# Context delivered by columns, the first tiles' row loads on ScalarE's queue, and the first cells' latents turned behind Q

**Profiler page.** One profiled execution on the slowest core, in us unless ns is written; L12 is line 12 of the kernel. 1 busy time (PEld: TensorE's weight loads), 2 busy tenths in 40 slices (PEclk: granted clock), 3 DMA queues, 4 the chain that ended last, 5 costly groups with the idle time before them and its releaser, 6 DMA issues.

```text
span 1617.1 us, 32374 instructions
## 1 busy us (share of the span) xinstructions
PE 1568.9 (97%) x9420; PEld 1386.4 (86%) x9420; DVE 1187.8 (73%) x2359; ACT 903.5 (56%) x3417; POOL 659.3 (41%) x613
## 2 busy tenths in 40 slices
PE   6989999999999999999999999999999988799998
PEld 6878888889888988888988888888888876688886
DVE  5667676767777787878777777787877855697764
ACT  4545555565656565555555555556555555454443
POOL 4444444454545454445444454444444543300000
PEclk9999999999999999999999999999999998999999
DMA  5465555555565555556655555556555565411111
GB/s 178 150 190 177 170 178 171 171 173 174 166 199 169 169 173 176 170 185 186 198 174 162 180 162 172 183 179 192 169 181 174 160 189 163 131 41 43 45 46 27
DMA packets 260311, 254.56 MB, mean 157 GB/s; under 512 B 31088, under 2 KB 178800, under 8 KB 260208
## 3 DMA queue, kind: packets, MB, share of 16 engines
q1 hardware_dynamic: 240768, 219.12, 45.1%
q10 hardware_dynamic: 19440, 34.15, 5.7%
HBM read 177.08 MB, written 76.09 MB: 157 GB/s over the span
## 4 chain that ended last, share of the span: by engine, by line
PE 88%; DVE 4%; DMA 2%; SPq 2%; issue 2%; ACT 1%; POOL 1%; DVEq 0%; ACTq 0%
PE ps_kv L1528 8%; PE ps_kv L1530 8%; PE ps_kv L1529 8%; PE ps_q L1530 7%; PE ps_q L1529 7%; PE ps_q L1528 7%; PE ps_y L1530 7%; PE ps_y L1528 7%; PE ps_y L1529 7%; PE ps_s L1574 7%; PE ps_o L1528 3%; PE ps_o L1529 3%; PE ps_o L1530 3%; PE ps_kv L1548 2%; PE ps_tq L1535 1%
## 5 line engine op out<-in xcount | busy, mean ns | idle before, releaser
L672 POOL TENSOR_TENSOR w_lo<-raw,w_hi 128x512 fp32r<-128x512 f32 x312 | 401.1, 1291 | 242.7 <-ACT w_hi L755 242.6
L667 POOL TENSOR_TENSOR ssq<-ssq,half 128x4 f32<-128x4 f32 x128 | 139.9, 1093 | 393.2 <-DVE ssq L998 393.2
L1528 PE MATMUL ps_kv<-w_hi,kvt_hi 128*128 128x256 f32 x1024 | 294.7, 288 | 2.0 <-DVE work L1024 2.0
L1530 PE MATMUL ps_kv<-w_hi,kvt_lo 128*128 128x256 f32 x1024 | 289.3, 283 | 0.0
L1529 PE MATMUL ps_kv<-w_lo,kvt_hi 128*128 128x256 f32 x1024 | 289.3, 283 | 0.0
L776 ACT ACTIVATE parts<-ps_o 128x512 fp32r<-128x512 f32 x128 | 76.4, 597 | 331.1 <-PE ps_o L1530 323.5
L800 ACT ACTIVATE ps_tp<-ps_s,nmax 128x128 f32<-128x128 f32 x512 | 173.5, 339 | 90.7 <-DVE nmax L1043 90.5
L1528 PE MATMUL ps_q<-w_hi,kvt_hi 128*128 128x512 f32 x512 | 212.6, 415 | 1.3 <-DVE kvt_lo L994 0.7
L1528 PE MATMUL ps_y<-w_hi,parts 128*128 128x512 f32 x512 | 205.5, 401 | 1.8 <-DVE y L1060 1.8
L1530 PE MATMUL ps_y<-w_hi,parts 128*128 128x512 f32 x512 | 203.7, 398 | 0.0
L1530 PE MATMUL ps_q<-w_hi,kvt_lo 128*128 128x512 f32 x512 | 202.6, 396 | 0.0
(11 more groups left out here) (338 smaller groups left out, 3470.7 us busy)
## 6 DMA issues: line engine op xcount, KB each, us to landing
raw<-in_L_xattn_Wq SPq DMA_DIRECT2D x128, 256.0 KB, 3.2
q_scratch<-work ACTq DMA_DIRECT2D x128, 256.0 KB, 2.4
work<-q_scratch SPq DMA_DIRECT2D x512, 64.0 KB, 2.2
raw<-in_L_xattn_Wo SPq DMA_DIRECT2D x128, 256.0 KB, 3.2
p_scratch<-work SPq DMA_DIRECT2D x128, 256.0 KB, 2.0
work<-p_scratch SPq DMA_DIRECT2D x512, 64.0 KB, 2.2
raw<-in_L_xattn_Wk SPq DMA_DIRECT2D x30, 256.0 KB, 3.0
raw<-in_L_xattn_Wv SPq DMA_DIRECT2D x30, 256.0 KB, 3.0
```

Of the source, the lines that this page charges most:

```text
L667: pow_ = lambda out, a, n: nc.gpsimd.tensor_tensor(out, a, half[:, 0:n], ALU.pow)
L672: nc.gpsimd.tensor_tensor(piece_home(w_lo, it, j), raw_piece(it, j), as_fp32(piece_home(w_hi, it, j)), ALU.subtract).then_inc(w_lo_set, 1)
L1528: mm(out, a_hi_, b_hi_, start=k == 0, stop=False)
L1530: last = mm(out, a_lo_, b_hi_, start=False, stop=k == n - 1)
```

**Starting point.**

| stretch (us) | PE busy (us) | what runs |
|---|---|---|
| whole span, 1617.1 | 1568.9 (97%) | DVE 73%, ACT 56%, POOL 41% |
| 0 to 20 | 10.71 | first loads, first cells |
| 20 to 40 | 16.25 | units 0 and 1 |
| 40 to 60 | 18.58 | units of iteration 0 |
| 200 to 300 | 100.00 | even units |
| 400 to 800, 800 to 1200 | 400.00, 400.00 | even units |
| 1200 to 1400 | 179.77 | last units, start of the expert stage |
| 1480 to 1520 | 40.00 | expert stage |
| 1560 to 1617 | 49.53 | last tiles |

**Computes.**

```python
def reference(x, ctx, g_xattn, g_ffn, Wq, Wk, Wv, Wo, q_norm_w, k_norm_w, gate_w, gate_b, w1, b1, w2, b2):
    x = x + tanh(g_xattn) * attention(layernorm(x), ctx)
    return x + tanh(g_ffn) * experts(layernorm(x))

def attention(latents, context):           # 32 heads of 128, 8 of them for K and V
    kv = concatenate([context, latents], axis=1)
    q = rms_norm(latents @ Wq) * q_norm_w  # per head
    k = rms_norm(kv @ Wk) * k_norm_w
    v = kv @ Wv
    return softmax(q @ k.T / sqrt(128)) @ v @ Wo    # each K/V head serves 4 Q heads

def experts(h):    # 3 experts: tanh, gelu, silu; a batch's two are chosen by the scores of its first row
    ratio = mean(abs(text rows)) / (mean(abs(vision rows)) + 1e-8)    # the first 19 rows are vision
    scores = softmax(concatenate([h, ratio]) @ gate_w + gate_b)
    return sum over the 2 chosen of top_score * (f(h @ w1 + b1) @ w2 + b2)
```

**Change tried.**

- The context is handed over by columns: the host lays each cell out with 128 features on the partitions (a change of order alone), so it is split straight from SBUF, and its TensorE transposes are gone, for the first four cells and for the twelve prepared later.
- The latents of cells 1 to 3 are turned after the Q products of units 0 to 2 (cell 1 after that of K as well); before, those of cells 2 and 3 were turned at the ends of units 0 and 1.
- The next rows are prepared from unit 2 of iteration 0 on, before from unit 4.
- The rows of the first three expert tiles are fetched from ScalarE's queue instead of SP's.
- Where attention ends and the expert stage begins the steps are in another order on all engines: `up(3)` and the last weighing of V stand before `down(0)`, the last output projection, `turn_h(2)` and `turn_act(2)` before `down(1)`, the loads of w2 are woven otherwise with the P transfers, and the adding of b2 comes after the sums of steps 0 to 2.

```diff
-    c_rows = ctx_rows.rearrange("b s d -> (b s) d").rearrange("(c p) d -> p c d", p=P)
+    c_cols = ctx_cols.rearrange("c p n -> p c n")
...
 
             if q == QUARTERS - 1:
                 return -UNITS
-            return CELLS if isinstance(it, int) and it == 0 else 0
+            return 2 if isinstance(it, int) and it == 0 else 0
...
-        first_bank = ((ps_y, ps_tp, ps_y, ps_y), (ps_tq, ps_s, ps_o, ps_o))
+        first_bank = (ps_tq, ps_s, ps_o, ps_o)
+
+        def first_cols(cell, src):
+
+            return by_chunk(first_bank[cell][:, :] if src else y[:, CELLS + cell, :], src)
...
             def load_x(it):
                 p = it + CELLS
-                sp.wait_ge(xn_set, p)
-                sp.wait_ge(ctx_t, p)
+                if not (isinstance(it, int) and it == 0):
+                    sp.wait_ge(xn_set, p)
+                    sp.wait_ge(ctx_lo, p)
                 sp.dma_start(xrow, row(x_rows, p)).then_inc(xrow_in, 16)
...
             def load_ctx(it):
                 p = it + CELLS
                 sp.wait_ge(xn_set, p + 1)
-                sp.dma_start(xrow, row(c_rows, p)).then_inc(crow_in, 16)
+                sp.dma_start(xrow, row(c_cols, p)).then_inc(crow_in, 16)
...
-            sp.dma_start(y[:, CELLS + 1, :], c_rows[:, 1, :]).then_inc(c_in[1], 16)
+            sp.dma_start(y[:, CELLS + 1, :], c_cols[:, 1, :]).then_inc(c_in[1], 16)
             for c in range(2, CELLS):
                 sp.dma_start(y[:, c, :], x_rows[:, c, :]).then_inc(x_in[c], 16)
-                sp.dma_start(y[:, CELLS + c, :], c_rows[:, c, :]).then_inc(c_in[c], 16)
+                sp.dma_start(y[:, CELLS + c, :], c_cols[:, c, :]).then_inc(c_in[c], 16)
...
             for s in range(UNITS):
                 unit_loads(0, s)
-                if s == 2:
+                if s == 1:
                     load_x(0)
                 if s >= CELLS:
                     load_y(1, s - CELLS)
+                if s == 4:
+                    load_ctx(0)
                 if s == 6:
-                    load_ctx(0)
+                    load_x(1)
...
-            load_x(1)
...
             for s in range(UNITS):
                 unit_loads(NIT - 1, s)
-                if s == 2:
-                    sp.wait_ge(tab_set, 1)
-                    sp.wait_ge(stat_out, 16)
-                if s in (2, 3):
-                    load_half(0, s - 2)
-                if s in (4, 6):
-                    load_tile(s // 2 - 1)
 
             def late_load(k):
                 if k < RING:
@@ -631,15 +632,16 @@
             late_load(0)
             get_q(N, 1)
             late_load(1)
-            put_p(N - 1, 0)
             late_load(2)
             late_load(3)
+            put_p(N - 1, 0)
+            late_load(4)
             get_p(N - 1, 0)
+            late_load(5)
             put_p(N, 1)
-            late_load(4)
-            late_load(5)
+            late_load(6)
             get_p(N, 1)
-            for k in range(6, LATE):
+            for k in range(7, LATE):
                 late_load(k)
             sp.wait_ge(pTlo_set, 1 + NUNIT)
             load_tile(3)
...
             def first_turned(cell, src):
-                turned, hi_set = ((ctx_t, ctx_hi), (lat_t, lat_hi))[src]
-                act_e.wait_ge(turned, cell + 1)
-                nc.scalar.activation(prep_dst(kvt_hi, 0, cell, src), bank_rows(first_bank[src][cell][:, :], src), ACT.Copy).then_inc(hi_set, 1)
+                hi_set = (ctx_hi, lat_hi)[src]
+                if src:
+                    act_e.wait_ge(lat_t, cell + 1)
+                else:
+                    act_e.wait_ge(c_in[cell], 16)
+                nc.scalar.activation(prep_dst(kvt_hi, 0, cell, src), first_cols(cell, src), ACT.Copy).then_inc(hi_set, 1)
...
@@ -827,8 +832,8 @@
                     q_part(i, q_bank)
                     if since(it, s, 3):
                         p_high(i - 3)
-                    if start and s == 0:
-                        first_turned(1, 1)
+                    if start and s < 3:
+                        first_turned(s + 1, 1)
                     if start and s in (1, 2):
                         first_turned(s + 1, 0)
...
@@ -847,15 +852,24 @@
                         k_part(k[0], k[2])
                     if start and s == 0:
                         first_turned(1, 0)
-                        first_turned(2, 1)
-                    if start and s == 1:
-                        first_turned(3, 1)
                     if not is_last(it):
                         put_q(i, s % 2)
                     if since(it, s, 3):
                         o_high(i - 3)
                     if is_last(it):
                         put_q(i, s % 2)
+                    if is_last(it) and s == 2:
+                        act_e.wait_ge(tab_set, 1)
+                        act_e.wait_ge(stat_out, 16)
+                    if is_last(it) and s in (2, 4, 6):
+                        load_first(s // 2 - 1)
+
+            def load_first(t):
+
+                half = P // NB
+                for b in range(NB):
+                    row = act_e.value_load(slot_t[0][0:1, NB * t + b:NB * t + b + 1], min_val=0, max_val=B - 1)
+                    act_e.dma_start(xt[t][b * half:(b + 1) * half, :], x2_dram[bass.ds(row * S, S), :]).then_inc(xt_in[t], 16)
...
-            functions(0)
             softmax(N - 2)
+            late_high(0)
             p_high(N - 3)
             h_high(1)
-            late_high(0)
-            o_high(N - 3)
-            softmax(N - 1)
             late_high(1)
             late_high(2)
-            a_high(0)
+            o_high(N - 3)
+            late_high(3)
+            softmax(N - 1)
             p_high(N - 2)
-            late_high(3)
+            functions(0)
+            o_high(N - 2)
             late_high(4)
             late_high(5)
-            o_high(N - 2)
-            functions(1)
+            a_high(0)
             late_high(6)
             p_high(N - 1)
             late_high(7)
+            functions(1)
             functions(2)
             o_high(N - 1)
             a_high(1)
             for k in range(8, LATE):
                 late_high(k)
-            for n in range(3, STEPS + 1):
+            h_high(2)
+            a_high(2)
+            functions(3)
+            for n in range(4, STEPS + 1):
                 if n % 2 and (n + 1) // 2 < NT:
                     h_high((n + 1) // 2)
...
             def rows_turned(p, dst_hi, dst_lo, src):
-                turned, hi_set, lo_set = ((ctx_t, ctx_hi, ctx_lo), (lat_t, lat_hi, lat_lo))[src]
-                dve.wait_ge(turned, p + 1)
-                V.tensor_scalar(dst_hi, bank_rows(ps_tq[:, :], src), 1.0, None, ALU.mult).then_inc(hi_set, 1)
+                hi_set, lo_set = ((ctx_hi, ctx_lo), (lat_hi, lat_lo))[src]
+                if src:
+                    dve.wait_ge(lat_t, p + 1)
+                else:
+                    dve.wait_ge(crow_in, (p - CELLS) * 16 + 16)
+                cols = by_chunk(ps_tq[:, :] if src else xrow, src)
+                V.tensor_scalar(dst_hi, cols, 1.0, None, ALU.mult).then_inc(hi_set, 1)
                 dve.wait_ge(hi_set, p + 1)
-                V.tensor_tensor(dst_lo, bank_rows(ps_tq[:, :], src), as_fp32(dst_hi), ALU.subtract).then_inc(lo_set, 1)
+                V.tensor_tensor(dst_lo, cols, as_fp32(dst_hi), ALU.subtract).then_inc(lo_set, 1)
 
...
-                    if start and s == 0:
-                        first_low(1, 1)
+                    if start and s < 3:
+                        first_low(s + 1, 1)
                     scale_q(i, q_bank)
                     turn_q(i, q_bank)
                     if start and s == 0:
@@ -1360,9 +1381,6 @@
                         step(0)
                     if start and s == 0:
                         first_low(1, 0)
-                        first_low(2, 1)
-                    if start and s == 1:
-                        first_low(3, 1)
                     if final and s == 5:
...
-            add_functions(0)
             normalise(N - 1)
             turn_p(N - 1)
-            a_low(0)
             p_low(N - 2)
             add_y(N - 3, CELLS + 1)
             dve.wait_ge(p_out, 16 * N)
             add_b1(1)
             o_low(N - 2)
+            add_functions(0)
             h_rows(2)
             add_b1(2)
+            a_low(0)
             p_low(N - 1)
+            add_y(N - 2, CELLS + 2)
             add_functions(1)
-            add_y(N - 2, CELLS + 2)
+            add_b1(3)
             o_low(N - 1)
             a_low(1)
+            add_functions(2)
+            h_low(2)
+            a_low(2)
             dve.wait_ge(b2_in, 16)
-            add_b2(0)
-            add_b2(1)
-            add_functions(2)
+            for n in range(4):
+                add_b2(n)
+            add_expert(0)
+            add_y(N - 1, CELLS + 3)
+            add_functions(3)
+            add_expert(1)
...
```

(97 more changed lines are left out.)

**Estimate beforehand.** TensorE was taken to set the pace in the middle (200 to 1200 us), with waits at start and end; 4.3 + 4.8 + 14 = 23 us takes 1620.3 to 1597 us, expected between 1587 and 1606.

**Effect.** The kernel now needs 1.4% less time.

The changed kernel takes 1597.05 us, the median of four runs (1596.41 to 1599.49), beside 1620.62 us for the kernel before (1619.8 to 1621.44): a ratio of 0.9857 with a 95% interval of 0.984 to 0.9874, or 23.6 us less.

What follows compares the result with a forecast made beforehand.

Steps and rivals of the forecast that it cites:

- The turns: Middle of the kernel: removing four context transposes frees TensorE's queue about 0.36 us per prepared cell, twelve cells, 4.3 us.
- The start: Kernel start: turning a later cell's rows behind the Q product covers TensorE's 3.7 us wait; with three context turns, about 4.8 us.
- The end: Kernel end: moved row loads and new order remove long TensorE waits; some return as shorter waits, so 14 us counted.
- four waits of 15.5 us: TensorE at the end: 4.9 us for Q, 3.0 before weighing V, 3.1 before first down product, 4.5 for an activation sum.
- some loss by the clock: At the end: the clock falls to 0.83 around the long waits, adding a few us that also come back.
- way to the other side: Six row loads hold ScalarE about 2 us each, softmax 12 us late, 9 us gained elsewhere: about 1624 us; slower 0.03.

**Why the prediction came true in its sum, and not in its parts.**

The main cause of the 23.6 us is threefold, and one number stands behind each. The order of the last steps is the largest: with it put back alone the kernel took 1607.0 us, against 1597.05. The place of the second row load in the sync queue comes next: with that one load back behind the broadcast loads the kernel took 1604.6 us. The removed turns of context give the third part, 4.4 us in the traces, 0.44 in each of ten iterations; no run put them back. Together they account for the 19.4 us between the two traces, within 0.2 us; the other 4.2 us lie in which executions were profiled. Below, the lead is the start of the same instruction before less after, and the end is the stretch from the scaling of Q of unit 122 to the second expert addition, 107.79 us before and 98.53 after.

**The turns (forecast 12 x 0.36 = 4.3 us): the mechanism was right, the price too low.** Between units 13 and 122, where TensorE is busy nearly throughout, the lead grew from 5.57 to 9.97 us. It grew by 0.44 us at one unit of each iteration, the one behind the turns that are gone (units 16 to 19 lead by 5.56 or 5.57 us, units 20 to 23 by 6.00 or 6.01), and not at all in the iterations that had none (9.97 at unit 92 as at unit 122). So work taken from a queue that never idles does show. But ten iterations made these 4.4 us: at 0.36 they would have made 3.6, and that 4.3 and 4.4 agree is luck. The product behind four turns is slower too: the next one starts 0.31 us after it (305.04 and 305.35 before), where without turns ahead of them the same two start 0.23 us apart, here first before, then after:

```profile
305.35 0.40 PE L1529 MATMUL ps_y<-w_lo,parts 128*128 128x512 f32 x1
```

```profile
309.14 0.39 PE L1551 MATMUL ps_y<-w_hi,parts 128*128 128x512 f32 x1
309.37 0.40 PE L1552 MATMUL ps_y<-w_lo,parts 128*128 128x512 f32 x1
```

**The start (forecast 4.8 us) was wrong.** The step that failed is that the time is won once unit 1's Q product covers the 3.7 us wait for the next cell's rows. TensorE did begin that Q product at 22.88 us, where before it began at 27.11. Then it waited 1.23 us for the same rows, 0.60 us for K and 1.09 us for the split of the context, all of which VectorE makes in its order:

```profile
27.09 0.66 PE L1558 MATMUL ps_o<-cst,rows 128*128 128x128 f32 x4 [1.23 <-DVE rows L993]
28.35 0.66 PE L1571 MATMUL ps_kv<-cst,work 128*128 128x128 f32 x4 [0.60 <-DVE work L1058]
30.09 0.55 PE L1551 MATMUL ps_kv<-w_hi,kvt_hi 128*128 128x256 f32 x1 [1.09 <-DVE kvt_lo L1003]
30.45 0.41 PE L1552 MATMUL ps_kv<-w_lo,kvt_hi 128*128 128x256 f32 x1
30.66 0.41 PE L1553 MATMUL ps_kv<-w_hi,kvt_lo 128*128 128x256 f32 x1
...
36.49 0.28 PE L1551 MATMUL ps_kv<-w_hi,kvt_hi 128*128 128x256 f32 x1
36.60 0.28 PE L1552 MATMUL ps_kv<-w_lo,kvt_hi 128*128 128x256 f32 x1
```

The wait of 1.09 us comes from the change itself. Context that is split straight from SBUF took VectorE 1.73 us here, while GpSimd split weights beside it (25.48 to 29.39 us), in all ten traces with the change; before, it was read from PSUM and took 0.68 us with GpSimd's splitting beside it, and the next cell's split from SBUF, with that splitting not beside it, took 0.68 us too. The 1.05 us more are nearly all of that wait; how much of them reached later units was not measured. First before, then after:

```profile
27.82 0.68 DVE L986 TENSOR_TENSOR kvt_lo<-ps_tp,kvt_hi 128x512 fp32r<-128x512 f32 x1
```

```profile
28.22 1.73 DVE L1003 TENSOR_TENSOR kvt_lo<-y,kvt_hi 128x512 fp32r<-128x512 f32 x1
...
33.26 0.68 DVE L1003 TENSOR_TENSOR kvt_lo<-y,kvt_hi 128x512 fp32r<-128x512 f32 x1
```

The products after those waits start 0.21 us apart and from 36 us on 0.12 us apart: they ran at half clock (0.83 granted between 20 and 40 us). At the scores of unit 0 both kernels stood at 38.6 us. At the scaling of unit 7's Q the changed kernel and the eight variants of it that keep its start stood between 102.1 and 104.1 us, the kernel before at 103.48: the start is worth -0.6 to 1.4 us. The clock is not what kept the rest away: the five of them with the clock of the trace before (0.91) were 0.5 to 1.4 us ahead there, and the one at full clock 0.9 us.

**The term that was missing (5.9 us).** The forecast had no term for the early preparation of the next rows. Before, VectorE waited 3.92 us at 116 us for a row load issued last behind four loads of gate weights and constants, and unit 8's work stood behind that wait. The earlier preparation frees the row buffer in time to issue that load ahead of them, at 96.28 instead of 109.79 us; this reason is read from the program's order, the effect of the place is measured. The load alone put back gave 17.54 us from unit 7 to unit 8, against 11.46 in the changed kernel and 17.33 before.

**The end (forecast 14 us) was right in direction and too large: 9.3 us.** The forecast counted four waits of 15.5 us and some loss by the clock as won, but for a small remainder, and this term was mis-sized. Two waits went: for Q from scratch (4.9 to 0.7 us) and for the third step's sum (4.5 to none). Two stayed. One, before a weighing of V, is 3.01 us before and after, and also with the row loads back on the sync queue. The forecast put it down to that queue, and the runs do not bear that out. The chain that the trace shows there lies between engines: TensorE turns the first tile's rows at 1326.76 us, ScalarE rounds them at 1327.39 after 3.25 us of waiting, VectorE takes the low part at 1328.02, and only then come the rounding and the low part of P (to 1330.26), on which TensorE's weighing at 1330.37 starts. The other, 3.1 us before the first down product, moved to the second one as 3.51 us: its releaser, shown only as "issue", is GpSimd's splitting of w2, which ends at 1381.43 us, and the product starts at 1381.62 (before, 1383.37 and 1383.56). New waits of 1.28 and 1.18 us stand behind ScalarE's row loads; with the loads put back the first went, and 1.00 us stayed at the place of the second. The move of these loads won 3.5 us up to that weighing of V (it starts 46.4 us into the end before, and with the loads put back, and 42.9 us after), and of these 2.3 us were left at the end with the new order (put back alone: 1601.6 us) and none with the old one (ends of 107.77 and 107.79 us). The forecast's way to the other side, six loads that hold ScalarE for 2 us each, had the price too high: two loads together held it for 1.69 to 2.02 us (and its sum gives 1623 us, not 1624).

The Trainium skill, on its page "DMA: Bandwidth & Descriptors", section "Issuing engines are not separate DMA queues", says that starting transfers on several engines saves only the time of the sequencer that starts them. The trace before agrees: there the sync queue issued the last pair of these loads from 1324.91 to 1326.63 us and only then, from 1326.73, the Q transfers that TensorE waited 4.9 us for.

**What stays open.** Which part of the new order makes its 9.2 us was not found. Put back alone, the third step's up product and the last weighing of V behind the first down product cost 2.7 us of the end, the wait for the bias b2 ahead of the third step's sum 1.0, both together 0.5, the old places of the w2 loads -0.4 and of the first step's functions -1.5, where two kernels with an unchanged end differ from the changed one by up to 1.2 us and from each other by 1.3. None of them, nor their sum, makes 9.2 us. No run had the rest alone: the last output projection, which stood behind the turn of the third step's sum and now stands ahead of it, the place of the first step's turn, and most of VectorE's and ScalarE's new order. With all of the old order TensorE waits 4.53 us at that turn with this projection still to come; with the projection ahead of it the same wait fell to 0.17 us in one run, and in another, where it was 4.46 us, the end came 1.0 us later. That points to the projection's place together with the rest, but it is argued, not shown. What is shown is the form that the loss takes: 2.3 us of idle time and 7.0 us of the same products at a lower granted clock (0.89 against 0.97).

That the total came out at 1597 us is therefore partly luck: 5.2 us too much at the start (4.8 against -0.4) and 4.7 at the end (14 against 9.3) stand against 5.9 us that were not forecast and the 4.2 us by which the profiled pair differs less than the medians (19.4 against 23.6).

**What to carry to other kernels.**

When TensorE never idles, count the cost of a group of instructions by the distance of starts, not by their duration, and count on until the starts are back at their usual distance: four turns listed at 0.60 us moved the next start by 0.36 and cost 0.44. Where it does idle, a wait that is covered by moving work ahead is won only if the next waits do not stand on the same engine: follow the other engine's order to the end of its stage first. And before blaming the unit in which work is prepared, look at what its load stands behind in the queue: here one load's place was worth as much as any of the rewrites that the change was about.

**What the runs showed of the hardware that was not expected.**

The same code gets different clocks from run to run. Nine traced runs share the changed kernel's code up to 96 us. Between 20 and 40 us the granted clock was 0.83 in three of them, which reached the scaling of unit 7's Q at 103.4 to 104.1 us, 0.91 in five (102.1 to 102.9 us) and 1.00 in one (102.6 us): 2.0 us between the first and the last, with the same code. A wait can so cost twice, once as idle time and again in products at half clock: in the changed kernel, after the wait of 3.51 us, the down products started 0.43 us apart and a little later 0.23, in a stretch with a granted clock of 0.83 (1380 to 1390 us):

```profile
1381.62 0.77 PE L1551 MATMUL ps_o<-w_hi,kvt_hi 128*128 x1 [3.51 <-issue]
1382.18 0.63 PE L1552 MATMUL ps_o<-w_lo,kvt_hi 128*128 x1
1382.61 0.63 PE L1553 MATMUL ps_o<-w_hi,kvt_lo 128*128 x1
...
1384.90 0.39 PE L1553 MATMUL ps_o<-w_hi,kvt_lo 128*128 x1
1385.13 0.39 PE L1551 MATMUL ps_o<-w_hi,kvt_hi 128*128 x1
```

These are the two levels, 1.2 and 2.4 GHz, that the Trainium skill's page "TensorE: Matmul & The Clock Gate" lists in its section "Part 1: The HAM clock gate (the "warmup" mystery)".

A load of ScalarE's function table took 1.28 us, and the next activation started 0.01 us after it. The Trainium skill's page "ScalarE: Activation LUTs", section "What ACT_TABLE_LOAD costs", gives 1283 ns for the load, which agrees, and a drain of 1380 ns with each switch to another set, which the rows here do not show: the activation before the load of 1343.77 us ended at 1343.75, and the one behind it started at 1345.06.
